# An FFN opening with only full copies of x ahead of the router, later high and low parts, four chunk buffers and more warm-up products

**Profile.** How to read it: one execution, slowest core, us unless ns; L and a number is a source line. 1 busy time by engine, 2 the same in 40 slices (tenths; PEclk the granted TensorE clock), 3 DMA queues, 4 the chain that set the end, 5 groups by cost and what they waited for, 6 DMA issues and landing times.

```text
span 1138.5 us, 17762 instructions
## 1 busy us (share of the span) xinstructions
PE 1107.5 (97%) x5620; PEld 925.2 (81%) x5620; DVE 798.3 (70%) x1860; ACT 639.6 (56%) x1344; POOL 385.2 (34%) x240
## 2 busy tenths in 40 slices
PE   4899999999999999999999999999999999999998
PEld 3667777888888888888888888888888887788887
DVE  6768641476767776767776677767677768899865
ACT  6545542366665666646566565666656667645341
POOL 0443646352342433334342352523424335200000
PEclk9899999999999999999999999999999999999999
DMA  9526133220202202021460202202022014586764
GB/s 368 209 93 241 55 94 111 75 65 11 64 9 74 64 10 64 9 64 49 172 221 9 64 18 64 64 9 64 9 74 64 10 64 168 188 282 219 235 212 148
DMA packets 88719, 116.40 MB, mean 102 GB/s; under 512 B 3440, under 2 KB 69104, under 8 KB 87664
## 3 DMA queue, kind: packets, MB, share of 16 engines
q1 hardware_dynamic: 88688, 116.01, 30.4%
HBM read 82.44 MB, written 33.55 MB: 102 GB/s over the span
## 4 chain that ended last, share of the span: by engine, by line
PE 87%; DVE 6%; ACT 3%; issue 1%; POOL 1%; DMA 1%; SPq 0%; DVEq 0%; POOLq 0%; ACTq 0%
PE at_proj L44 17%; PE at_proj L46 17%; PE at_proj L45 17%; PE at_out L1123 7%; PE at_pt L1110 6%; PE ff_z_ps L286 5%; PE at_score L1092 4%; PE at_score L1093 3%; POOL ff_xs_lo L669 1%; PE at_pt L44 1%; PE at_pt L46 1%; PE at_pt L45 1%; PE at_proj L1077 1%; PE at_score L44 1%; PE at_score L45 1%
## 5 line engine op out<-in xcount | busy, mean ns | idle before, releaser
L44 PE MATMUL at_proj<-xn_hi,w_hi 128*128 128x512 f32 x824 | 333.6, 405 | 1.6 <-POOL w_lo L1813 0.8
L46 PE MATMUL at_proj<-xn_hi,w_lo 128*128 128x512 f32 x824 | 322.8, 392 | 0.0
L45 PE MATMUL at_proj<-xn_lo,w_hi 128*128 128x512 f32 x824 | 321.3, 390 | 0.0
L46 PEld LDWEIGHTS at_proj<-xn_hi,w_lo 128*128 128x128 f32 x824 | 154.6, 188 | 34.5
L1797 POOL TENSOR_TENSOR at_turning<-at_turning,rope_table 128x512 f32<-128x512 f32 x64 | 82.8, 1294 | 289.4 <-DVE at_turning L1499 289.4
L44 PEld LDWEIGHTS at_proj<-xn_hi,w_hi 128*128 128x128 f32 x824 | 154.9, 188 | 29.1 <-issue 1.2
L45 PEld LDWEIGHTS at_proj<-xn_lo,w_hi 128*128 128x128 f32 x824 | 155.3, 188 | 27.5
L1297 ACT ACTIVATE at_prob<-at_score,at_neg_max 128x512 f32<-128x512 f32 (+3 forms) x256 | 133.5, 526 | 71.2 <-DVE at_neg_max L1527 70.8
L1805 POOL TENSOR_TENSOR w_lo<-w_stage,w_hi 128x1024 fp32r<-128x1024 f32 x45 | 114.4, 2558 | 162.9 <-ACT w_hi L1259 162.9
L1306 ACT ACTIVATE at_pt_hi<-at_pt 128x512 fp32r<-128x512 f32 (+1 forms) x192 | 94.0, 524 | 99.7 <-PE at_pt L1110 98.9
L1544 DVE TENSOR_TENSOR at_pt_lo<-at_pt,at_pt_hi 128x512 fp32r<-128x512 f32 (+1 forms) x192 | 112.1, 598 | 42.1 <-ACT at_pt_hi L1306 41.1
(11 more groups left out here) (214 smaller groups left out, 1924.9 us busy)
## 6 DMA issues: line engine op xcount, KB each, us to landing
w_stage<-_attn_hidden_states_dram SPq DMA_DIRECT2D x17, 512.0 KB, 6.4
z_store<-z SPq DMA_DIRECT2D x16, 512.0 KB, 2.8
w_stage<-in_L_attn_Wq_dram SPq DMA_DIRECT2D x16, 512.0 KB, 3.8
w_stage<-in_L_attn_Wk_dram SPq DMA_DIRECT2D x16, 512.0 KB, 5.1
w_stage<-in_L_attn_Wv_dram SPq DMA_DIRECT2D x16, 512.0 KB, 6.2
att_store<-at_att_t SPq DMA_DIRECT2D x32, 256.0 KB, 2.0
at_turning<-z_store SPq DMA_DIRECT2D x16, 512.0 KB, 5.4
w_stage<-in_L_attn_Wo_dram SPq DMA_DIRECT2D x12, 512.0 KB, 4.3
```

The costliest lines, as they stand in the source:

```text
L44: pe.matmul(out, sh, mh, start=first, stop=False, skip_group_check=reopened)
L45: pe.matmul(out, sh, ml, start=False, stop=False, skip_group_check=reopened)
L46: return pe.matmul(out, sl, mh, start=False, stop=final, skip_group_check=reopened)
```

**Old kernel.**

| what | us |
|---|---|
| median of three runs | 1139.62 (1138.88 to 1139.66) |
| the profiled execution's own time | 1140.27 |
| its span | 1138.5 |
| TensorE busy | 1107.5 (97%) |
| VectorE, ScalarE, GpSimd busy | 798.3, 639.6, 385.2 |
| last products of tile 0 wait for the last chunk of GpSimd until | 42.70 |
| products of tile 1 begin | 43.74 |
| `in_scale` behind the last products of tile 3 begins | 77.92 |
| products of tile 5 begin | 88.69 |
| TensorE's wait for transposes behind `xn_lo`, 9 to 130 us | 2.2, in 2 times |
| TensorE's wait for `xn_full` ahead of the gate, 9 to 130 us | 1.9, in 2 times |

**Reference program.**

```python
xn = layernorm(x)                                   # (4, 512, 1024)
s  = attention(xn, Wq, Wk, Wv, Wo)                  # 16 heads, causal, rotary
xf = xn.reshape(-1, 1024)
routing   = softmax(xf @ gate_w.T)                  # 8 experts
in_scale  = routing @ in_channel_scale
out_scale = routing @ out_channel_scale
g = silu(((xf * in_scale) @ sign(weight).T) * out_scale + bias)
out = x + s * g
```

**Change tried.** For batch 0 ScalarE makes only the full copy from PSUM. The high part is made later from the full copy in SBUF, by VectorE for tiles 0 and 1 (of which tile 0's low part too is made ahead of the router), by ScalarE for tiles 2 and 3. The low part of batch 1 is also read from the full copy. In round 0 the scaled chunks go through four buffers, two of them in `z`. The warm-up products are more and stand elsewhere. Tile 0 is computed by a loop of its own, with the high products of chunk k ahead of the low ones of k-1. In batch 0 the order is also another: transposes, gate and router of batch 1 stand later among the products, and the first four `in_scale` of round 1 stand behind the last product of tile 3 and not between its chunks. VectorE does the statistics of tiles 8 and 9 behind the first four `scale` of round 1. The store of batch 0's parts comes later in the queue.

```diff
-WARM = (6, 2, 4)
+WARM = (10, 6, 2, 7, 2)
-        X_BANKS = {1: 1, 2: 0, 3: 1}
+        X_BANKS = {1: 1, 2: 0}
+        def xs_buffer(r, k):
+            if r == 0 and k % 4 >= 2:
+                return z[:, 1, (k % 2) * SEQ:(k % 2 + 1) * SEQ]
+            return xs_full[:, k % 2, :]
...
+            def first_tile():
+                pe.wait_ge(x_full, 6)
+                for k in range(KT + 1):
...
+                    if k < KT:
+                        pe.wait_ge(xs_h, k + 1)
+                        pe.wait_ge(signed, k + 1)
+                        first_part(k, xs_hi)
+                    if k + 3 < KT:
+                        in_scale(0, k + 3)
+                    if k >= 1:
+                        wait_xs_low(pe, 0, k - 1)
+                        last = first_part(k - 1, xs_lo)
+                last.then_inc(z_mm, 1)
...
             pe.wait_ge(ident_copies, 1)
+            warm(WARM[0])
             x_transposes(0)
             x_transposes(1)
-            warm(WARM[0])
+            pe.wait_ge(gate_in, 16)
+            gate(0, (0, 1))
+            warm(WARM[1])
             x_transposes(2)
             x_transposes(3)
-            pe.wait_ge(gate_in, 16)
-            gate(0, (0, 1))
             gate(0, (2, 3))
-            warm(WARM[1])
+            warm(WARM[2])
             gate_transposes(0)
-            warm(WARM[2])
+            warm(WARM[3])
             route_transposes(0)
+            warm(WARM[4])
...
                 if j == 0:
-                    x_transposes(m)
-                    ffn(QT * j + 1, range(2, 4))
-                    x_transposes(m + 1)
-                    ffn(QT * j + 1, range(4, KT))
...
+                    ffn(1, range(4))
+                    x_transposes(4)
+                    ffn(1, range(4, KT))
+                    x_transposes(5)
+                    ffn(2, range(4))
+                    x_transposes(6)
+                    ffn(2, range(4, 6))
+                    x_transposes(7)
+                    ffn(2, range(6, KT))
+                    ffn(3, range(2))
+                    gate(1)
+                    ffn(3, range(2, 4))
+                    gate_transposes(1)
+                    ffn(3, range(4, 7))
+                    route_transposes(1)
+                    ffn(3, range(7, KT))
+                    for k in range(4):
+                        in_scale(1, k)
...
# ScalarE
             ln_root(0, 2)
+            x_copy(0)
+            x_copy(1)
             sign(0)
+            ln_root(1, 2)
             chan_high(0)
-            x_high(0)
-            ln_root(1, 2)
-            x_high(1)
             sign(1)
-            x_high(2)
-            x_high(3)
+            x_copy(2)
+            x_copy(3)
...
# VectorE
-            x_low(1)
-            x_low(0)
-            x_low(2)
-            x_low(3)
             chan_low(0)
+            first_high(0)
+            first_low(0)
+            first_high(1)
             router(0)
...
+            z_scale(2)
+            router(1)
+            scale(1, range(4))
+            ln_stats(8, 2)
+            z_scale(3)
+            for j in range(1, BATCH):
...
+                scale(j, range(4, KT))
+                if j == 1:
+                    ln_finish(m, 2)
```

More of the change, by code:

```diff
@@ L113, in ffn_block @@
         x_tr, x_full, x_lo = sem("ff_x_tr"), sem("ff_x_full"), sem("ff_x_lo")
+        first_hi, first_lo = sem("ff_first_hi"), sem("ff_first_lo")
         xn_out = [sem(f"ff_xn_out{i}") for i in range(2)]
@@ L130, in wait_xs_low, with low_count @@
             engine.wait_ge(xs_l[k % 2], (KT * r + k) // 2 + 1)
+        def xs_buffer(r, k):
+            if r == 0 and k % 4 >= 2:
+                return z[:, 1, (k % 2) * SEQ:(k % 2 + 1) * SEQ]
+            return xs_full[:, k % 2, :]
+        def low_count(n, b):
+            return 2 * (n - QT) + b + 1
         def tokens(r):
@@ L155, in store_xn @@
             def store_xn(j):
-                sp.wait_ge(x_lo, 8 * (j + 1))
+                if j == 0:
+                    sp.wait_ge(first_lo, QT)
+                else:
+                    sp.wait_ge(x_lo, 8 * j)
                 sp.dma_start(xn_store[j, :, 0, :, :], raw(xn[j][PHI][:])).then_inc(xn_out[j], 16)
@@ L183, in _ @@
             for j in range(BATCH):
-                if j < 2:
+                if j == 1:
                     store_xn(j)
@@ L191, in _ @@
                     load(n)
+                if j == 0:
+                    store_xn(j)
                 if j == 2:
@@ L212, in x_transposes @@
                     if n == 3:
-                        pe.wait_ge(x_lo, b + 1)
-                    elif n >= QT:
-                        pe.wait_ge(x_lo, 2 * (n - 1) + b + 1)
+                        pe.wait_ge(x_full, b + 1)
+                    elif QT <= n <= 2 * QT:
+                        pe.wait_ge(x_full, 2 * (n - 1) + b + 1)
+                    elif n > 2 * QT:
+                        pe.wait_ge(x_lo, low_count(n - 1, b))
                     if n >= QT and n % QT == 0:
@@ L257, in in_scale @@
                     pe.wait_ge(route_sb, r + 1)
-                    pe.wait_ge(x_lo, 2 * tiles_in(r))
+                    pe.wait_ge(x_full, 2 * tiles_in(r))
+                    if r >= 2:
+                        pe.wait_ge(x_lo, low_count(tiles_in(r) - 1, 1))
                 if KT * r + k >= 2:
@@ L269, in ffn @@
                 for k in ks:
-                    if k == 0 and n < 2:
-                        pe.wait_ge(x_lo, (6, 8)[n])
+                    if k == 0 and n == 1:
+                        pe.wait_ge(x_full, 4)
                     elif k == 0:
@@ L281, in ffn @@
                         wait_xs_low(pe, r, k)
-                    if n == 0:
-                        pe.wait_ge(signed, k + 1)
                     for part in (xs_hi, xs_lo):
@@ L292, in ffn, with first_part @@
                     last.then_inc(z_mm, 1)
+            def first_part(k, part):
+                for o in range(2):
+                    last = pe.matmul(z_ps[0][:, o, :], part[:, k, 0:P], keep["sign_t"][:, k, o * HALF:(o + 1) * HALF],
+                                     start=(k == 0 and part is xs_hi), stop=(k == KT - 1 and part is xs_lo))
+                return last
+            def first_tile():
+                pe.wait_ge(x_full, 6)
+                for k in range(KT + 1):
+                    if k % 4 == 0 and k < KT:
+                        h = k // 4
+                        if h == 1:
+                            pe.wait_ge(osc_sb, 1)
+                        pe.matmul(osc_ps[:], route_t[:, 0, 0:P], keep["chan_out"][:, h * HALF:(h + 1) * HALF],
+                                  start=True, stop=True).then_inc(osc_mm, 1)
+                    if k < KT:
[8 more added lines that the diff above has]
+                last.then_inc(z_mm, 1)
             pe.wait_ge(ident_copies, 1)
+            warm(WARM[0])
             x_transposes(0)
             x_transposes(1)
-            warm(WARM[0])
+            pe.wait_ge(gate_in, 16)
+            gate(0, (0, 1))
+            warm(WARM[1])
             x_transposes(2)
             x_transposes(3)
-            pe.wait_ge(gate_in, 16)
-            gate(0, (0, 1))
             gate(0, (2, 3))
-            warm(WARM[1])
+            warm(WARM[2])
             gate_transposes(0)
-            warm(WARM[2])
+            warm(WARM[3])
             route_transposes(0)
+            warm(WARM[4])
             pe.wait_ge(chan_lo, 1)
-            for k in range(4):
+            for k in range(3):
                 in_scale(0, k)
             pe.wait_ge(chan_lo, 2)
[L311 to L314, removed]
+            first_tile()
             for j in range(BATCH):
@@ L325, in _ @@
                     ffn(QT * j, range(6, KT))
-                ffn(QT * j + 1, range(2))
                 if j == 0:
-                    x_transposes(m)
-                    ffn(QT * j + 1, range(2, 4))
-                    x_transposes(m + 1)
-                    ffn(QT * j + 1, range(4, KT))
[L332 to L336, removed]
+                    ffn(1, range(4))
[16 more added lines that the diff above has]
+                        in_scale(1, k)
                 else:
+                    ffn(QT * j + 1, range(2))
                     if more:
@@ L347, in _ @@
                     ffn(QT * j + 2, range(2, 5))
[L348 to L358, removed]
-                    if more:
-                        in_scale(j + 1, k - 4)
+                    if more:
+                        gate(j + 1)
+                    ffn(QT * j + 2, range(5, 7))
+                    if more:
+                        gate_transposes(j + 1)
+                    ffn(QT * j + 2, range(7, KT))
+                    ffn(QT * j + 3, range(4))
+                    if more:
+                        route_transposes(j + 1)
+                    for k in range(4, KT):
+                        ffn(QT * j + 3, (k,))
+                        if more:
+                            in_scale(j + 1, k - 4)
         @block.scalar
```

(101 more changed lines are left out.)

**Forecast.** TensorE sets the pace behind 44 us; before, it waits for ScalarE's copies, the router and GpSimd. A gain of 8.5 us less 8.0 at the border leaves 0.5, the lower clock adds 0 to 4: 1140.5 us, within 1136 to 1145.

**After the run.** The changed kernel takes 1147.07 us (median of six runs, 1144.1 to 1147.98), the kernel of before 1139.70 us: 7.4 us slower by the medians. The runs of the changed kernel lie 3.9 us apart, those of before 0.9 us. The profiled run of the changed kernel is one of its faster ones: it took 1145.91 us, with a span of 1144.1 against 1138.5 us.

The account below looks back on a forecast made before the run.

Parts of the forecast that it names:

- no clear difference as the likeliest case: Whole kernel: a time within 0.2% of before had chance 0.41, slower by over 0.2% 0.34, faster by over 0.2% 0.25.
- The opening gains 5.5 us at tile 1: Opening: gate copy about 4 us earlier, GpSimd's low parts from near 27 to 37 us, tile 1 near 38.3 not 43.74.
- Small waits among tiles 1 to 3 go, and the lead grows to 8.5 us at the end of tile 3: Tiles 1 to 3: about 2.5 us of small waits go, 0.9 us of scale products move; tile 3 ends near 69.4 us.
- Unprepared chunks leave TensorE idle twice for 3.5 us at the border: Border to batch 1: some 3.5 us idle for first chunk and chunk 2's scale, another 3.5 for VectorE's work before chunk 4.
- Tile 8's transposes wait about 1.4 us for the normalisation, and the border takes 18.8 us: Tile 4: transposes of tile 8 wait about 1.4 us; tile 4 ends near 88.2 us against 88.7 before.
- The lower clock may cost 0 to 4 us more: Border: two idle stretches of 3.5 us can bring the lower clock again, for 0 to 4 us more.
- its gains of 5.5, 2.5 and 0.9 us: Up to tile 3's end: 5.5 at tile 1, about 2.5 of small waits, 0.9 of scale products moved behind tile 3.
- its priced costs of 3.5, 3.5 and 1.4 us: Border: idle for first chunks 3.5, VectorE's statistics and z before chunk 4 3.5, tile 8's transposes waiting about 1.4.
- The forecast's rival: Round 1's chunks come in time and the opening's 5 us lead survives: 1134.5 us; faster by over 0.2% had chance 0.25.

**Why the prediction was wrong.**

It forecast 1140.5 us, within 1136 to 1145, with no clear difference as the likeliest case; the kernel took 1147.1 us. (A tile is 128 tokens, a round four tiles. The scaled input of a round comes in eight chunks. The border is the stretch from the end of tile 3's products to the start of tile 5's.)

**The main cause** is the place of one normalisation. The change put VectorE's statistics of tiles 8 and 9 between round 1's chunks 3 and 4, and their normalisation behind chunk 7. Tile 8's transposes, which TensorE has in the middle of tile 4, wait for it. As changed, the kernel is 7.4 us slower than before; with both moved ahead of the chunks it took 1138.9 us, which is before's time within the interval (0.3 us less, ratio 0.9984 to 1.0003). With the statistics alone moved it was still 6.8 us slower, so it is the late normalisation that carries most. In the traces the border takes 10.8 us before, 23.8 us as changed and 14.3 us with both moved: 3.6 us of the 13.0 that it grew by are left with the chunks unprepared, and the other 9.4 us hang on the place of statistics and normalisation. A part of that is shown by itself: with GpSimd's bias addition kept out of the normalisation's way its fourth small operation took 0.17 us instead of 2.30, and the kernel 1144.9 us, 5.8 us over before.

Step by step:

- *The opening gains 5.5 us at tile 1.* Right in direction, too large: 3.7 us in the profiled run, 1.5 to 1.9 us in the profiled experiments whose warm-up products ran slowly. Two terms were mis-sized. GpSimd's eight low parts started 0.7 us late and went from 27.7 to 39.4 us, 11.7 us and not 10.4: one of them took 2.32 us instead of 1.30 beside a subtraction of VectorE, and ScalarE's signs held up its high parts for the rest (ScalarE was busy 5.00 of 5.00 us from 30 to 35). And warm-up products were counted only as a help to the clock; six of them stand behind the gate's first products and ahead of tile 2's transposes; where both ran at the lower pace the transposes came 1.9 us later.
- *Small waits among tiles 1 to 3 go, and the lead grows to 8.5 us at the end of tile 3.* Those waits went; the lead was 6.2 us, 2.3 us smaller. The opening's shortfall is 1.8 us of it. The rest, 0.5 us, was not isolated; a new delay stands at the start of tile 1, where tile 4's normalisation has an operation of 2.24 us beside GpSimd's bias addition and the clock was 0.51.
- *Unprepared chunks leave TensorE idle twice for 3.5 us at the border.* The places were right. The waits measured 0.55 + 1.72 = 2.3 us and 3.1 us, less than forecast. Their cost alone was measured in the kernel of before: with the first four scale products moved behind tile 3 it took 1142.2 us, 3.0 us more.
- *Tile 8's transposes wait about 1.4 us for the normalisation, and the border takes 18.8 us.* **This is the step that failed.** The border took 23.8 us. The wait itself was 2.0 us, but the transposes began 19.4 us behind tile 3's end where the forecast comes to about 16.0 (88.2 for the end of tile 4, less 2.8 for the transposes and last products, less 69.4), since the five small operations and the first application took 5.5 us (85.5 to 91.0). The sum has no term for that; in the opening, where GpSimd does nothing, the same chain takes 1.8 us with 0.17 us for each small operation. At the border GpSimd works without a pause from 85.1 to 90.0 us. Three of the five waited for it, 3.7 us in all (0.68 + 1.22 + 2.30 less 3 times 0.17). The trace of the kernel before had shown it, beside bias additions of GpSimd and once in a chain of the same five operations; it was not read as a warning:

```profile
88.17 1.69 DVE L522 TENSOR_SCALAR ff_ln<-ff_moments 128x2 f32<-128x2 f32 x1
...
92.26 2.39 POOL L674 TENSOR_TENSOR z<-z,bias 128x1024 f32<-128x1024 f32 x1 [2.42 <-DVE z L606]
...
92.29 2.39 DVE L534 TENSOR_TENSOR ff_ln<-ff_ln 128x2 f32<-128x2 f32 x1
```

- *The lower clock may cost 0 to 4 us more.* It came, at the border, but in two parts that must be kept apart. Ahead of the wait for the normalisation it cost nothing: with the idle stretches filled and the clock at 1.00 the transposes began as late, 19.45 us behind tile 3, and the kernel took 1148.1 us. Behind that wait it does cost: from tile 8's transposes to tile 5 the changed kernel took 4.4 us, and 2.8 us (93.67 - 90.87) when GpSimd's addition was kept out of the way and the wait was shorter, at a granted clock of 1.00.

The 3.4 us by which the transposes came later than forecast, and the 1.6 us of slow work behind them (4.4 less 2.8), are the 5.0 us by which the border was missed; the 2.3 us that the lead lacked at the end of tile 3 are the rest of the miss at tile 5. Two sums of the forecast do not close: its gains of 5.5, 2.5 and 0.9 us come to 8.9 where it has 8.5, and its priced costs of 3.5, 3.5 and 1.4 us to 8.4 where it has 8.0. The two slips cancel in the time.

The forecast's rival, chunks in time and the lead kept, did not come about even with the old order put back behind the new opening: that kernel took 1140.6 us, 1.4 us over before. Its lead of 1.9 us was gone by tile 4's transposes, which began 1.3 us later than before: they waited 1.45 us for a normalisation that was itself held up by GpSimd (2.22 us for two columns).

**What to carry to other kernels.**

Price a chain of small dependent operations of VectorE from a stretch where GpSimd is as busy as it will be in the new place: between GpSimd's operations it is cheap, beside them each link can last as long as one of those. When work is moved later on an engine's list, ask which engine waits for its last piece, and not only what it pushes back. Warm-up products ahead of work on the path are priced at the lower clock, and filling idle time in front of a wait that another engine ends brought nothing here.

**What the runs showed of the hardware.**

- Operations of VectorE on two columns took as long as GpSimd's running operation lasted: 0.68, 1.22 and 2.30 us instead of 0.17, and the last of them 0.17 again once GpSimd's addition was moved. A reciprocal, with one input, took 0.16 us beside a running GpSimd operation. The Trainium skill, SBUF — State Buffer, section "Who interferes with whom", says that a VectorE instruction with two SBUF inputs contends with a GpSimd one that reads SBUF, that a `tensor_scalar` operation can when it runs in a two-port mode, and that the one that issues first has the shared ports for its whole instruction while the other is blocked. The traces agree, with the three durations above; which mode the one of 2.30 us, a `tensor_scalar`, ran in, no row shows.
- It works the other way too. In the changed kernel low parts are subtracted from a copy in SBUF and not from PSUM, and one bias addition of GpSimd beside five such subtractions took 6.24 us:

```profile
53.79 6.24 POOL L788 TENSOR_TENSOR z<-z,bias 128x1024 f32<-128x1024 f32 x1 [9.73 <-DVE z L710]
...
54.76 1.29 DVE L647 TENSOR_TENSOR xn_lo<-xn_full,xn_hi 128x512 fp32r<-128x512 f32 x2
```

  Elsewhere the same addition takes 2.4 us. The sixth of these subtractions began beside it as well and took 2.65 us instead of 0.69. The addition was not on the path.
- With one instruction list, TensorE's first gate products and six warm-up products took 1.07 + 1.65 us in some runs and 1.9 + 2.7 to 2.9 us in others. In most of the long ones the records put the granted clock at 1.00 in that stretch, so the products' own lengths are the better witness. This fits the wide spread of the changed kernel's times, though the spread itself was not taken apart.
